# New places for VectorE's sums and maxima, GpSimd's products and gathers, and two TensorE stages in a three-layer attention kernel

**Profile.** The page is one execution under the profiler, slowest core; times in us unless marked ns, Lnnn a source line. Parts: engine busy times, 40 slices in busy tenths (PEclk is TensorE's granted clock), DMA queues, the critical chain, the costliest instruction groups (busy, mean ns, idle before and its releaser), DMA issues.

```text
span 281.4 us, 12465 instructions; the slowest of 8 cores (276.4 to 281.4 us)
## 1 busy us (share of the span) xinstructions
PE 230.1 (82%) x5457; PEld 179.9 (64%) x5457; DVE 214.6 (76%) x432; ACT 179.8 (64%) x398; POOL 133.1 (47%) x166
## 2 busy tenths in 40 slices
PE   5778799998988988988989889889889899866510
PEld 5646577676766766766867767667668677655410
DVE  4431766988988988989889889889899888887450
ACT  0133668767867876777777678668777777773300
POOL 4773535635644654565366456545554532022210
PEclk9999999999999999999999999999999999999555
DMA  3100000000000000000000000000000000000000
GB/s 69 19 18 11 11 12 11 11 10 12 10 10 12 9 11 10 10 13 8 12 10 10 13 10 10 10 10 11 14 8 11 10 2 5 2 2 2 1 1 0
DMA packets 3099, 3.04 MB, mean 11 GB/s; under 512 B 1918, under 2 KB 2060, under 8 KB 3046
## 3 DMA queue, kind: packets, MB, share of 16 engines
q0 software_dynamic: 2112, 1.77, 3.6%
q1 hardware_dynamic: 686, 0.28, 0.6%
q10 hardware_dynamic: 248, 0.20, 0.3%
HBM read 2.24 MB, written 0.00 MB: 8 GB/s over the span
## 4 chain that ended last, share of the span: by engine, by line
DVE 60%; PE 24%; ACT 6%; issue 4%; DMA 1%; POOL 0%; DVEq 0%; ACTq 0%
DVE probs L744 14%; DVE probs L758 12%; DVE top L751 11%; DVE den L732 10%; PE ps_s L439 7%; PE ps_ty L458 5%; DVE inv L738 4%; PE ps_key L393 4%; DVE num_h L772 3%; ACT mix L672 3%; DVE partial L784 3%; PE ps_ty L449 2%; ACT probs L681 2%; PE ps_ty L427 2%; DVE partial_skip L766 1%
## 5 line engine op out<-in xcount | busy, mean ns | idle before, releaser
L247 POOL DMA_INDIRECT tok_main<-in_tables,row_main x44 | 46.7, 1062 | 64.6 <-PE ps_val L404 58.9
L672 ACT ACTIVATE mix<-ps_ty,same 117x312 f32<-117x312 f32 (+1 forms) x132 | 60.6, 514 | 17.0 <-PE ps_ty L427 17.0
L393 PE MATMUL ps_key<-x,key_w 64*64 64x234 f32 (+1 forms) x528 | 66.2, 364 | 0.9 <-ACT x L633 0.9
L751 DVE TENSOR_REDUCE top<-ps_s 103x12 f32<-103x468 f32 (+1 forms) x66 | 42.0, 637 | 31.9 <-PE ps_s L439 31.9
L439 PE MATMUL ps_s<-keys,x 64*39 64x78 f32 x1548 | 48.5, 236 | 14.6 <-DVE probs L758 12.2
L458 PE MATMUL ps_ty<-mix,vals 117*64 117x117 f32 x688 | 45.6, 272 | 14.3 <-ACT mix L672 14.1
L439 PEld LDWEIGHTS ps_s<-keys,x 64*39 64x39 f32 x1548 | 35.9, 114 | 28.8 <-issue 26.7
L633 ACT ACTIVATE keys<-ps_key 128x468 f32<-128x468 f32 (+1 forms) x66 | 37.3, 565 | 21.0 <-PE ps_key L393 21.0
L458 PEld LDWEIGHTS ps_ty<-mix,vals 117*64 117x64 f32 x688 | 36.5, 138 | 21.4 <-issue 20.3
L681 ACT ACTIVATE probs<-probs 103x468 f32<-103x468 f32 (+1 forms) x66 | 39.1, 592 | 15.1 <-DVE probs L758 15.1
L732 DVE TENSOR_REDUCE den<-probs 103x12 f32<-103x468 f32 x66 | 41.5, 629 | 5.6 <-ACT probs L681 5.6
(11 more groups left out here) (86 smaller groups left out, 215.3 us busy)
## 6 DMA issues: line engine op xcount, KB each, us to landing
tok_main<-in_tables,row_main POOLq DMA_INDIRECT x44
tok_rest<-in_tables,row_rest POOLq DMA_INDIRECT x22, 2.5
key_in<-in_w_key ACTq DMA_DIRECT2D x1, 144.0 KB, 3.3
val_in<-in_w_val SPq DMA_DIRECT2D x1, 144.0 KB, 4.0
res_w<-in_wres_t SPq DMA_DIRECT2D x2, 32.0 KB
num_in<-in_num ACTq DMA_DIRECT2D x1, 52.4 KB
fin_in<-in_w_fin SPq DMA_DIRECT2D x1, 41.8 KB
cat_sb<-in_cat SPq DMA_DIRECT2D x1, 27.1 KB
```

The source lines that it names most:

```text
L247: pool.indirect_dma_start(out=tok_main[:, c, t, :], out_offset=None, in_=tab_rows, in_offset=bass.IndirectOffsetOnAxis(ap=row_main[:, c, t ...
L393: last = nc.tensor.matmul(ps_key[half, h * G * TOK:h * G * TOK + groups_in(c) * TOK], key_w[half, n, h, :], tokens_of(n, c)[half], start=T ...
L672: last = nc.scalar.activation(mix[n][:, :, j, 0:groups_in(c), :].rearrange("p n g q -> p g n q"), ps_ty[0:TOK, 0:groups_in(c), TURNED:TURN ...
L751: nc.vector.tensor_reduce(top[n][0:rows].rearrange("p t h j -> p t (h j)"), ps_s[0:rows, :, 0:J * H * F].rearrange("p t (r k) -> p t r k", ...
```

**Old kernel.**

| what | value |
|---|---|
| time, median of 3 runs | 283.78 us (282.14 to 284.11) |
| the profiled execution's own time | 283.35 us |
| its span on the slowest core | 281.4 us |
| spans of the 8 cores | 276.4 to 281.4 us |
| TensorE matmul busy | 230.1 us (82%) |
| VectorE busy | 214.6 us (76%) |
| ScalarE busy | 179.8 us (64%) |
| GpSimd busy | 133.1 us (47%) |
| chain that ended last, by engine | VectorE 60%, TensorE 24%, ScalarE 6% |
| stretch 100 to 150 us, busy | TensorE 44.49, VectorE 43.61, ScalarE 36.85, GpSimd 26.77 us, granted clock 1.00 |
| stretch 260 to 281 us, busy | TensorE 4.94, VectorE 7.37, ScalarE 3.41, GpSimd 2.71 us, granted clock 0.50 |

**Task.**

```python
num_emb = num_features[:, :, None] * W_num[None] + b_num[None]
cat_emb = cat_tables[jnp.arange(26), cat_features]
x = jnp.concatenate([num_emb, cat_emb], axis=1)           # 39 tokens x 64
for l in range(3):
    Q, K, V = ((x @ w[l].T).reshape(b, 39, 2, 32) for w in (W_Q, W_K, W_V))
    attn = softmax(einsum('bqhd,bkhd->bhqk', Q, K) / sqrt(32))
    out = einsum('bhqk,bkhd->bqhd', attn, V).reshape(b, 39, 64)
    x = out @ W_O[l].T + x @ W_Res[l].T
y = sigmoid((x.reshape(b, -1) @ W_final.T + b_final).squeeze(-1))
```

**Patch.** Nothing is computed otherwise; only the order of four engines' lists changes. GpSimd's second gather moves ahead of the skip product and waits for the scores of layer 1 and no longer for that layer's values. TensorE makes the scores of layer 2 ahead of layer 0's keys for the next chunk. ScalarE copies `x` of the next chunk earlier, and does all three parts of `spread(0)` ahead of `exponentials(1)`. VectorE takes layer 2's sums ahead of layer 0's, adds the heads later, and takes layer 2's maxima and subtraction ahead of layer 1's sums, inverse and probabilities.

```diff
@@ GpSimd @@
                         add_bias(ahead2)
+                    if past1 is not None:
+                        pool.wait_ge(s_done[1], past1 + 1)
+                    gather_next(i, 1)
                     if past2 is not None:
                         multiply_skip(past2)
-                    if past1 is not None:
-                        pool.wait_ge(val_done[1], past1 + 1)
-                    gather_next(i, 1)
                     if past3 is not None:
                         multiply_worth(past3)
@@ TensorE @@
                         values_taken = (val_ready[1], past1 + 1)
-                    if ahead1 is not None:
-
-                        wait(*keys_taken)
-                        pe.wait_ge(x_ready[0], ahead1 + 1)
-                        project_keys(0, ahead1)
-                        keys_taken = (key_ready[0], ahead1 + 1)
                     if past2 is not None:
...
                         score(2, past2)
                         scores_taken = (sub_ready[2], past2 + 1)
+                    if ahead1 is not None:
+
+                        wait(*keys_taken)
+                        pe.wait_ge(x_ready[0], ahead1 + 1)
+                        project_keys(0, ahead1)
+                        keys_taken = (key_ready[0], ahead1 + 1)
@@ ScalarE @@
                         take_keys(1, past1)
-                    if past2 is not None:
-                        take_y(1, past2)
-                    if this is not None:
-                        take_values(0, this)
                     if ahead1:
                         take_x(ahead1)
                     if past2 is not None:
+                        take_y(1, past2)
+                    if this is not None:
+                        take_values(0, this)
+                    if past2 is not None:
                         take_keys(2, past2)
                     if this is not None:
-                        spread(0, this, (0,))
+                        spread(0, this)
                     if past1 is not None:
                         exponentials(1, past1)
-                    if this is not None:
-                        spread(0, this, range(1, J))
-                    if past1 is not None:
                         take_values(1, past1)
@@ VectorE @@
                         subtract(0, this)
                     if past4 is not None:
                         head_logits(past4)
+                    if past3 is not None:
+                        sums(2, past3)
+                    if past4 is not None:
                         head_means(past4)
-                        add_heads(past4)
                     if this is not None:
                         sums(0, this)
                         invert(0, this)
...
                     if past1 is not None:
                         maxima(1, past1)
                         subtract(1, past1)
+                    if past4 is not None:
+                        add_heads(past4)
                     if past3 is not None:
-                        sums(2, past3)
                         invert(2, past3)
                     if past2 is not None:
                         skip_logits(past2)
+                        maxima(2, past2)
+                        subtract(2, past2)
                     if past1 is not None:
                         sums(1, past1)
                         invert(1, past1)
                         probabilities(1, past1)
-                    if past2 is not None:
-                        maxima(2, past2)
-                        subtract(2, past2)
```

More of the change, by code:

```diff
@@ L703, in _ @@
                         take_keys(1, past1)
+                    if ahead1:
+                        take_x(ahead1)
                     if past2 is not None:
@@ L707, in _ @@
                         take_values(0, this)
-                    if ahead1:
-                        take_x(ahead1)
                     if past2 is not None:
```

**Effect.** The edit saved 3.9% of the run time.

The changed kernel takes 272.03 us (median of 4 runs, 271.61 to 273.63) against 283.48 us before: 0.961 of the time, 95% interval 0.956 to 0.967. The profiled execution took 272.14 us and its slowest core 270.3 us; the cores span 268.7, 266.6, 270.3 and 268.4 us on the first die and 262.2, 262.9, 266.5 and 266.8 us on the second. In a few executions one die ran at a lower granted clock and took longer (284.72 us, at 0.82 on cores 0 to 3, in the kernel with only GpSimd's list changed); the intervals leave these out.

The account below looks back on a forecast made before the run. VectorE was taken to bound the 11.0 us step, with TensorE's 9.8 us of work stopping the fall; 1.0 us less over 18 full steps and a few partly filled ones gave 283.8 - 19 = 265 us, range 258 to 274.

Parts of the forecast that it names:

- the 0.9 us round trip through the score banks: Before layer 0's maxima: VectorE idles 0.9 to 0.97 us while layer 2's subtraction frees banks and TensorE writes scores; should go.
- VectorE bounds the kernel before, and idles only in the round trip: Full pipeline: VectorE sets the 11.0 us step, idling only 0.9 to 0.97 us, always before layer 0's maxima.
- Products take 0.65 us when they do not meet GpSimd's, and 1.12 to 1.17 us when they do: VectorE's probability products: about 0.5 us lost to GpSimd's products, often twice a step; gather first frees both.
- I take 9.9 to 10.1 us a step, 1.0 us less: Full step: VectorE alone would allow 1.3 to 1.9 us less, but TensorE, busy 9.8 us a step, stops it sooner.
- the term that I named and did not price: VectorE's adding of heads: it can now meet GpSimd's `worth` product, so part of the gain may return; no size given.
- Start and tail stay as they are: Filling and end of the pipeline: no change in time from the reordering.
- the forecast 19: Whole kernel: 19 us saved, from 283.8 to 265 us.
- The sum: Whole kernel: 1.0 us less over 18 full steps and a few partly filled ones, 283.8 - 19 = 265 us.
- The way to the other side: TensorE's wait for layer 1's probabilities plus layer 2's score wait cost over 1 us a step: about 287 us; slower 0.06.

**Why the time fell by 11.5 us and not by 19.**

The prediction was 265 us (258 to 274) from 283.8; measured were 272.03 us from 283.48, in the range but 7 us above its centre. The main cause of the gain is the one forecast: a full step of the pipeline went from 11.02 to 10.20 us, because two delays of VectorE went away, the 0.9 us round trip through the score banks and the time in which its probability products were held by GpSimd's products (44.2 us busy in 44 products before, 28.6 after). Part of this was given back by a third delay, of the adding of the two heads.

- **VectorE bounds the kernel before, and idles only in the round trip.** Right. When its products alone were freed, the step fell by 0.9 us with the round trip still there. In the kernel after, the round trip's wait is gone too. With layer 2's maxima and subtraction alone put back at the end of VectorE's step, the wait (0.82 us) and a step of 10.85 us came back. That kernel took 287.6 us, but its step does not explain why this is more than before: on one die its cores spanned 277.0 to 278.8 us, as before the change.
- **Products take 0.65 us when they do not meet GpSimd's, and 1.12 to 1.17 us when they do.** Right, and this is the larger part by itself: with only GpSimd's list changed the kernel took 274.1 us against 283.0 on its chip. The Trainium skill, "SBUF — State Buffer", section "Who interferes with whom", says that a VectorE instruction with two SBUF inputs and a GpSimd instruction that reads SBUF exclude each other for a whole instruction, and that issue order decides who waits. The trace agrees: before the change a product that started at 159.97 us took 0.65 us, and the GpSimd product that started at 160.00 took 1.12 us and not 0.64.

```profile
160.00 1.12 POOL L297 TENSOR_TENSOR skip<-x,skip_w 128x234 f32<-128x234 f32 x1 [0.38 <-ACT x L633]
```

- **The parts do not add up.** GpSimd's part alone gave 9.0 us, the rest alone 6.2 us (276.8 us), both together 11.5. GpSimd's part alone brought the step from 11.0 to 10.0-10.1 us on one die and 10.1-10.3 on the other, the rest alone to 9.9 and 10.6-10.7, both together to 10.2 on both. So on the first of these dies GpSimd's part, on top of the rest, lengthens the step from 9.9 to 10.2 us: with it the adding of the heads takes 1.67 us, and without it 0.16.
- **"I take 9.9 to 10.1 us a step, 1.0 us less": missed, 10.20 us, 0.82 less.** The failed step is that TensorE, at 9.8 us of work, stops the fall. It was not TensorE, though the chain that ended last puts 76% on it: in the changed kernel without the gathers of the last 18 chunks its step is 9.5 us at 49.96 of 50 us busy, so its floor was below my 9.8. It was the term that I named and did not price, that adding the heads can now meet the `worth` product. The gather, put ahead of both GpSimd products, makes it meet `skip` and `worth` one behind the other: 1.67 us in a full step, 27.8 us in all against 8.2 before. With this one operation back in its old place a step took 9.62 us on one die, whose cores spanned 253.5 to 254.8 us, but 10.06 to 10.12 us on the other, which sets the time: 270.5 us.
- **"Start and tail stay as they are": missed for the start on one die.** GpSimd's second gather of a step now waits for layer 1's scores and no longer for its values, and while the pipeline fills the third follows right behind it; both run just when ScalarE should begin to spread probabilities. On one die ScalarE started at 35.55 us, 2.0 us late and 0.6 us after the gathers, TensorE idled, and its clock fell to 1.2 GHz. That core reached chunk 3 at 52.6 us and not 49.0, which is 3.6 of the 8.8 us that it lacks of the forecast 19. The stall came with GpSimd's part and went with the gathers: on the die concerned the third step took 10.9 to 12.7 us with only GpSimd's list changed, 8.6 to 9.0 with all but GpSimd's list changed, and 8.6 in the changed kernel without the gathers of the last 18 chunks, where the whole change has 10.5 to 12.0. On the other die the start kept its time (46.7 to 46.4 us), and a core's span there fell by 13.5 us.
- **The sum.** It was 18 full steps and some partial ones at 1.0 us each, 19 us, from a pipeline read as full from 45 to 245 us. That count is a miss too: in the trace before, the 16 steps from 49 to 225 us on core 2 take about 11 us, and the two behind them only 10.0. The 16 gave 13.4 us on core 2, the slowest after. So of the 8.8 us that it lacks, about 3 are steps counted too many, 2.6 the smaller gain of a step and 3.6 the start; the tail gave back 0.4. All three misses go the same way, and the range held because its slow side was 9 us wide.
- **The way to the other side.** It was that TensorE would wait for layer 1's probabilities, which now come last in the step. It waits 0.24 us a step for them: the wait is there, and small.

What stays open: why an engine resumes late behind a gather on one die and not on the other, and why it is the first die on one chip and the second on the other. That the gathers do it is shown by leaving them out; how they do it is not. Not every wait that ends inside a gather is lengthened, and for the longest one the trace names only `remote`, another core or an unknown queue. Moving the third gather elsewhere, so that both dies would keep 9.6 us, was not tried. The new orders of TensorE's and ScalarE's lists were never undone alone, so their share is not known.

**What to carry to other kernels.**

When two engines exclude each other, price every instruction that can meet the other's, small ones too: one on 6 numbers per partition lasted 1.67 us because two products of GpSimd stood behind each other. The busy total does not show it: VectorE's was 214.6 us before and after. Undo the parts of a reordering one at a time, as each may save what another gives back. And read the fill and every die apart: the slowest core took 272 us in one version and 270.5 in another whose better die was 9 us faster.

**What the runs showed of the hardware that I had not expected.**

- A held VectorE instruction did not get its turn between two products of GpSimd that followed each other directly: started at 148.46, it passed the end of the first (148.96) and ended at 150.13, behind the second (150.10). So it went in every full step from 90 to 210 us on cores 2 and 5 (1.66 to 1.89 us). The Trainium skill, "SBUF — State Buffer", section "SBUF: two separate sides", gives the shared ports to whichever starts first, for its whole instruction; here the one that waited longer did not come next.
- On one die, some ScalarE and VectorE instructions whose wait ended while GpSimd issued a gather began only 0.1 to 0.8 us after the gather's end, at the same place in step after step. Not all do: with the adding of the heads back in its old place, on that same die one of ScalarE's copies of keys began at 143.99 us (core 6), 0.04 us behind its matmuls and in the middle of a gather (142.93 to 144.30 us), and so in nearly every full step. On the other die the delayed ones mostly began at once, at the same place of the same kernel; only with GpSimd's part undone was it up to 0.7 us late there too, in some steps. It shows in the kernel before too, where it cost nothing: `worth` is copied 0.98 us after the end of its matmuls on core 1 and 0.07 us after it on core 4, in the same place relative to a gather. Before core 1, TensorE, GpSimd and ScalarE:

```profile
145.12 0.61 PE L415 MATMUL ps_val<-x,out_w 64*39 64x117 f32 x16
145.35 1.22 POOL L255 DMA_INDIRECT tok_rest<-in_tables,row_rest  x1 [0.18 <-issue]
146.71 0.56 ACT L633 ACTIVATE worth<-ps_val 103x468 f32<-103x468 f32 x1 [1.11 <-PE ps_val L415]
```

- The 22 chunks' gathers move 1.8 MB and TensorE never waits for their data in a full step, yet with 18 chunks' gathers left out the kernel took 258.0 us and not 272.
